# Reordered work in a three-phase kernel: when TensorE's products, transposes and projections are issued

**Profile.** One profiled execution on the slowest core, in us unless ns is written; L12 is line 12 of the kernel. 1 busy time (PEld: TensorE's weight loads), 2 busy tenths in 40 slices (PEclk: granted clock), 3 DMA queues, 4 the chain that ended last, 5 costly groups with the idle time before them and its releaser, 6 DMA issues. The chain is left out here.

```text
span 679.6 us, 22454 instructions
## 1 busy us (share of the span) xinstructions
PE 617.3 (91%) x7874; PEld 514.9 (76%) x7874; DVE 509.8 (75%) x1362; ACT 354.9 (52%) x902; POOL 313.1 (46%) x406
## 2 busy tenths in 40 slices
PE   1989898985899999999969999999999999999885
PEld 0777777774899999999847777777777777777663
DVE  3686767486466666666647988898888988889886
ACT  3463636443344444444455766657566576657442
POOL 1155565464840000000032676576666666667775
PEclk9999999997799999999979999999999999999997
DMA  9128282733534333333350104121240313112120
GB/s 293 68 86 291 103 292 93 262 117 133 164 115 121 112 122 117 118 109 124 117 186 2 34 19 146 44 86 28 65 126 19 95 27 87 35 27 86 34 66 32
DMA packets 60123, 71.39 MB, mean 105 GB/s; under 512 B 7612, under 2 KB 55068, under 8 KB 60028
## 3 DMA queue, kind: packets, MB, share of 16 engines
q1 hardware_dynamic: 50956, 52.61, 24.0%
q0 software_dynamic: 6656, 16.86, 7.7%
q10 hardware_dynamic: 2416, 0.59, 0.4%
HBM read 38.45 MB, written 31.59 MB: 103 GB/s over the span
## 5 line engine op out<-in xcount | busy, mean ns | idle before, releaser
L1746 POOL TENSOR_TENSOR tick_a<-lane 128x1 f32<-128x1 f32 x32 | 6.2, 194 | 149.1 <-POOLq L836 146.8
L1749 POOL DMA_INDIRECT yg<-d_grouped_y,from_row x64 | 62.4, 975 | 15.5 <-issue 11.6
L980 ACT ACTIVATE hb<-e_h 88x256 fp32r<-88x256 f32 x72 | 27.4, 380 | 52.7 <-PE e_h L955 52.7
L87 PE MATMUL e_up<-wb,xb 128*128 x144 | 53.4, 371 | 0.5 <-issue 0.5
L1012 DVE TENSOR_TENSOR h_sb<-e_up,silu 128x176 f32<-128x176 f32 x72 | 24.6, 342 | 36.3 <-ACT silu L975 36.3
L1558 ACT ACTIVATE with_mem<-a_ring 128x340 f32<-128x340 f32 x128 | 46.9, 449 | 6.4 <-PE a_ring L1402 6.4
L87 PE MATMUL e_y<-wd,hb 88*128 x146 | 48.8, 334 | 1.0 <-DVE hb L1019 1.0
L1774 POOL TENSOR_TENSOR mem_rows<-mem_rows 128x512 f32<-128x512 f32 x16 | 24.2, 1515 | 52.6 <-DVE mem_rows L1726 52.6
L1686 DVE TENSOR_TENSOR probs<-a_ring,causal 128x256 f32<-128x256 f32 x128 | 45.1, 415 | 3.3 <-remote 3.3
L88 PE MATMUL e_up<-wb,xb 128*128 x144 | 47.3, 328 | 0.0
L89 PE MATMUL e_up<-wb,xb 128*128 x144 | 47.2, 328 | 0.0
(11 more groups left out here) (300 smaller groups left out, 2051.6 us busy)
## 6 DMA issues: line engine op xcount, KB each, us to landing
xg<-d_rows SPq DMA_DIRECT2D x77, 128.0 KB, 2.0
d_grouped_y<-y_sb SPq DMA_DIRECT2D x73, 128.0 KB, 1.8
d_base<-xn_in SPq DMA_DIRECT2D x8, 512.0 KB
xn_in<-d_xn SPq DMA_DIRECT2D x4, 1024.0 KB
total<-d_base SPq DMA_DIRECT2D x8, 512.0 KB, 4.0
out<-total SPq DMA_DIRECT2D x7, 512.0 KB, 3.4
mem_rows<-in_w_up SPq DMA_DIRECT2D x4, 704.0 KB
v<-in_x_tok SPq DMA_DIRECT2D x2, 1024.0 KB
```

Of the source, the lines that this page charges most:

```text
L87: pe.matmul(out, a[0], b[0], start=start, stop=False)
L980: act.activation(hb[o][0][:, :, :], ps_h[o][0:FC, 0:2 * P].rearrange("p (k n) -> p k n", k=2), ACT.Copy).then_inc(s_hh, 1)
L1749: pool.indirect_dma_start(yg[tile % GATHERS][:, k, :], None, d["grouped_y"], bass.IndirectOffsetOnAxis(ap=c["from"][:, k, tile:tile + 1], ...
```

**Old kernel.**

| | before |
|---|---|
| median of three runs | 681.02 us |
| the profiled execution | 681.48 us, span 679.6 us |
| TensorE matmul busy | 617.3 us (91%) |
| VectorE busy | 509.8 us (75%) |
| ScalarE busy | 354.9 us (52%) |
| GpSimd busy | 313.1 us (46%) |
| TensorE busy from 200 to 300 us (expert phase) | 100.00 of 100 us |
| TensorE busy from 460 to 610 us (attention phase) | 146.19 of 150 us |

**Reference program.**

```python
x = L0_attn_hidden_states                     # (4, 1024, 256)
xn = layernorm(x)
return x + attn(xn) + ffn(xn)

def attn(x):                                  # 16 heads of 16
    q, k, v = x @ w_q.T, x @ w_k.T, x @ w_v.T
    sq = elu(q) + 1
    # coarse: sq on the sum of 4 memories; fine: on each of them, weighted by a softmax
    # e = sigmoid(relu(coarse @ eg_w1.T + eg_b1) @ eg_w2.T + eg_b2)
    memory_output = e * fine + (1 - e) * coarse
    local = causal_linear_attention(q, k, v)  # elu features, running state
    out = gate * memory_output + (1 - gate) * local
    return out @ w_o.T

def ffn(x):                                   # 8 experts of 176, two per token, one shared of 352
    cw = top2(softmax(x @ gate_weight.T))
    g = silu(x @ w_gate[e].T) * (x @ w_up[e].T)
    return sum_e(cw[:, e] * (g @ w_down[e].T)) \
        + (silu(x @ sw_gate.T) * (x @ sw_up.T)) @ sw_down.T
```

**Change tried.** In the token phase, `down` issues the products of pieces 2 and 0 for the first row tile of each of its two PSUM banks, and only then waits for the low half of piece 1. In the expert phase, the transposes of the hidden rows stand in front of the second layer, and VectorE makes the low half of the hidden rows before it copies the result. In attention, the q, k or v pieces that stood between the memory products (`norms`) and the weighted values (`values`) stand with the tile's first piece, in front of the output projection; transposes (`xT`) of that place stay; and `hidden` is issued ahead of `state`.

```diff
@@ -352,17 +352,23 @@
                         mm.then_inc(s_lgT, 1)
 
                     def down(s):
+
+                        def rows_by(j, f):
+                            return three(pe, ps_y[j // 2][:, (j % 2) * H:(j % 2 + 1) * H],
+                                         [hT[i][0:SF[f], HSLOT[s, f], j * P:(j + 1) * P] for i in range(2)],
+                                         [sd[i][0:SF[f], f, :] for i in range(2)], f == 2, f == 1)
+
+                        pe.wait_ge(s_hl, b * NB + 3 + 2 * s)
+                        for j in (0, 2):
+                            pe.wait_ge(s_base, b * 2 * NS + 2 * s + j // 2 - 1)
+                            for f in (2, 0):
+                                rows_by(j, f)
                         pe.wait_ge(s_hl, b * NB + 4 + 2 * s)
-                        for j in range(TS):
-                            if j % 2 == 0:
-                                pe.wait_ge(s_base, b * 2 * NS + 2 * s + j // 2 - 1)
-                            for f in range(len(SF)):
-                                mm = three(pe, ps_y[j // 2][:, (j % 2) * H:(j % 2 + 1) * H],
-                                           [hT[i][0:SF[f], HSLOT[s, f], j * P:(j + 1) * P] for i in range(2)],
-                                           [sd[i][0:SF[f], f, :] for i in range(2)],
-                                           f == 0, f == len(SF) - 1)
-                            if j % 2:
-                                mm.then_inc(s_y, 1)
+                        for j in (0, 2):
+                            rows_by(j, 1)
+                            for f in (2, 0, 1):
+                                mm = rows_by(j + 1, f)
+                            mm.then_inc(s_y, 1)
 
                     def early_rows():
                         pe.wait_ge(p_x, 16 * KC)
@@ -948,13 +954,14 @@
 
                 pe.wait_ge(s_ga[(u + 2) % UNROLL], 16 * (slot // UNROLL) + (16 if u < 2 else 32))
                 transposed((u + 2) % UNROLL, q)
-                down(at_dn, n, q)
 
                 pe.wait_ge(s_h, n)
+                pe.wait_ge(s_hl, n - 1)
                 for f in range(2):
                     mm = pe.transpose(ps_h[o][0:FC, f * P:(f + 1) * P], h_sb[o][:, f * FC:(f + 1) * FC],
                                       c["ident"][:, :])
                 mm.then_inc(s_hT, 1)
+                down(at_dn, n, q)
             down(at[0][1], SLOTS + 4, 0)
 
         @block.scalar
@@ -1014,10 +1021,10 @@
                     dve.wait_ge(s_xh, n + 3)
                     dve.tensor_tensor(xb[q][1][:, :, :], ps_x[q][:, 0:H].rearrange("p (k n) -> p k n", k=KC),
                                       xb[q][0][:, :, :].bitcast(F32), ALU.subtract).then_inc(s_xl, 1)
-                    result(n, q, it * 32 + 16 + (16 if u >= 2 else 0))
                     dve.wait_ge(s_hh, n)
                     dve.tensor_tensor(hb[o][1][:, :, :], ps_h[o][0:FC, 0:2 * P].rearrange("p (k n) -> p k n", k=2),
                                       hb[o][0][:, :, :].bitcast(F32), ALU.subtract).then_inc(s_hl, 1)
+                    result(n, q, it * 32 + 16 + (16 if u >= 2 else 0))
             result(SLOTS + 4, 0, SLOTS * 8 + 16)
 
             dve.wait_ge(s_tables, 1)
@@ -1122,6 +1129,8 @@
 
         keys_side, middle, end = there(keys_side), there(middle), there(end)
         ahead, behind = (there(x) for x in values_side)
+        in_front = [x for x in ahead if x[0] != "xT"]
+        ahead = [x for x in ahead if x[0] == "xT"]
         order += [("scores", b, t, j) for j in range(4)]
         if i > 1:
             order.append(("outT", *tiles[i - 2], 0))
@@ -1134,14 +1143,14 @@
             first = [("q", 1, 1, j) for j in range(KC)]
             order += first + parts(first, ".act") + parts(first, ".dve")
         order.append(("keys", b, t, 0))
-        order += keys_side
+        order += keys_side + in_front
         if i > 1:
             order.append(("oproj", *tiles[i - 2], 0))
-        order += late + middle + parts(keys_side, ".act")
-        order += [("state", b, t, 0), ("hidden", b, t, 0), ("fold", b, t, 0)]
+        order += late + middle + parts(keys_side + in_front, ".act")
+        order += [("hidden", b, t, 0), ("state", b, t, 0), ("fold", b, t, 0)]
         if i:
             order += [("fine", *tiles[i - 1], j) for j in range(KC)]
-        order += parts(keys_side, ".dve")
+        order += parts(keys_side + in_front, ".dve")
         if i + 1 < len(tiles):
             order += [("norms", *tiles[i + 1], j) for j in range(NB3)]
         if t == 0:
```

**Outcome.** Change in run time: +6.3%.

The changed kernel takes 724.61 us (median of ten runs, 720.15 to 726.75), against 681.43 us for the kernel before in the same sessions: a ratio of 1.0627 (95% interval 1.0600 to 1.0654). The prediction of 666 us, 657 to 675, and faster, was wrong.

A forecast was written before the change was run, and what follows sets the result against it. TensorE was taken to bound all three phases. From 681 us, 6 (token phase) and 11 (expert phase) came off, attention giving nothing: 664, stated as 666 us because part of the filled waits should come back elsewhere; range 657 to 675.

The forecast's parts named there:

- joined projections: Attention phase: joining two projection groups in about 20 tiles saves a slower first product, 0.50 against 0.40 us, giving 2 us.
- later memory products: Attention phase: memory products come some 1.5 us later and lose slack towards the next tile's transposes, taking back about 2 us.
- The rival that was named: Attention: later memory products make every tile wait 0.7 us for coarse rows, 22 us over 32 tiles, about 686 us; slower 0.06.
- filled waits: Token phase: twelve products that need only earlier pieces fill TensorE's seven waits, 7.8 us in all, giving about 6 us.
- Two turns a slot from transposes to products: Expert phase, 72 slots: one of two turns a slot goes, about 0.09 us each, 6.5 us in all.
- the hidden rows were to be ready earlier: Expert phase: transposes and the split of hidden rows run a stage ahead, giving some 0.07 us a slot, 5 us.

**Why the prediction was wrong.**

**The main cause.** The change put the second q, k or v piece in front of the output projection for TensorE, but one list orders all engines. VectorE, which works in order, had the sum with the output projection ahead of the weighted memory products, and now stood there for 35.2 us over the phase instead of 2.9. The same change put the second elu step ahead of the coarse rows, where it took 1.5 us in each of 13 tiles. Both delays meet in the 13 tiles behind a pair of q or k pieces: in most of them TensorE waits 0.9 us for the attended rows, 0.55 us for the coarse rows and some 0.7 us for a PSUM bank that VectorE has still to read, and then runs its projections at a granted clock of 0.50 to 0.69, about 1.5 us slower. That is 13 x (2.1 + 1.5) = 47 of the 52 us; the rest is not accounted for. With VectorE's order alone altered, weighted products ahead of that sum, the kernel took 678.3 us instead of 724.6.

**The step that failed.** For attention the prediction set a gain of 2 us for joined projections against 2 us for later memory products, "which leaves nothing from this phase". It followed what the new place of the projections delays in TensorE's line, and from there only the way of the memory products over ScalarE and VectorE. What stands on VectorE behind the output projection, which comes later too, the second elu step in front of the coarse rows, and the clock behind the waits were not in the sum. With attention's old order and the other phases changed the kernel took 672.7 us, so the phase cost 52 us, not 0.

**The rival that was named was not the cause.** The way to a slower kernel was said to be memory products that come 1.5 us later on TensorE, and a wait of 0.7 us for coarse rows in each tile. Waits for coarse rows did come (10.4 us in 13 waits), but from VectorE's line: in the run with VectorE reordered the memory products were as late, and TensorE waited 1.4 us for coarse rows.

**One delay was not enough.** Each of two repairs gave back most of the loss: VectorE's order 46 us, the second elu step moved back into the next tile 40 us (685.0 us), though that step took only 20 us over the phase and VectorE still stood 20.2 us at the sum. The two delays are not additive: each repair also brought the clock back, and the 19 us that projections at the lower clock had added in the 13 tiles fell to under 2 us. Waits lower the clock, and a slow clock delays the output projection for which VectorE stands. Filling two waits a tile with spare transposes brought 10 of the 13 tiles back to full clock, took the kernel to 705.3 us, and VectorE's standing from 35.2 to 20.4 us; so the clock makes up 16 to 19 us of the loss. How long a chain on VectorE a tile can bear before TensorE waits was not measured by itself.

The Trainium skill (TensorE: Matmul & The Clock Gate, HAM oscillation) describes a loop whose waits bring TensorE back to its lower clock in each round, with the price paid every time. The trace agrees: a granted clock of 0.50 to 0.69 behind the waits of each of the 13 tiles, in one of them 0.53 right behind a stretch with 1.57 of 3.20 us busy, and 0.87 to 0.93 over each 50 us from 390 to 640 us, against 1.00 before. No single wait ahead of these stretches was longer than 1.62 us.

**The token phase: size off.** The forecast was 6 us from filled waits. The waits fell from 7.8 to 0.6 us, but the last first-layer products of the phase start only 3.2 us sooner (152.7 instead of 155.9 us), and the experts' first products start at 174.1 instead of 173.3 us. TensorE's waits for the routing mask grew from 1.3 to 3.2 us meanwhile. Nothing of the gain reached the next phase; TensorE waits there for rows from memory, 6.0 us against 5.8 at the longest. What holds that boundary was not tested.

**The expert phase: as forecast.** Two turns a slot from transposes to products were to become one, and the hidden rows were to be ready earlier, 11 us together; from first to last product it went from 166.9 to 156.2 us, 10.7 us less. Where the turn went, the first product's distance to the next start fell from 0.25 to 0.17 us, and the hidden rows are ready 0.9 us early instead of 0.14. What each of the two gave was not measured apart.

**What to carry to other kernels.**

When one list orders several engines, follow a move through each engine's line: ask what stands behind the item that now comes later, and whether it needs it. Take for each engine the waits of a tile, and not its busy share: VectorE was 71% busy in the changed kernel and still set the pace once it stood in front of ready work. A circle of two engines that wait for each other grows when the waits lower TensorE's clock: here some 2.1 us of waits in a tile cost another 1.5 us behind them.

**What the hardware showed that was not expected.**

- Added work made a kernel faster: 11 spare transposes in each of 13 tiles, 724.6 to 705.3 us (16 us by the ratios), with the projections of 10 of these tiles back at full clock. In one of these tiles TensorE had waited 0.89, 0.55 and 0.68 us, and its clock was then granted at 0.53.
- The second elu step on VectorE took 1.51 to 1.53 us in all 13 tiles where the first took 0.69. In the tile looked at, GpSimd was adding rows at the same time (1.65 us, 579.34 to 580.99, and 1.07 us from 581.06). The first step overlaps GpSimd as well, for 0.5 us, so what decides it stays open. With the second step back in the next tile it took 0.68 us, so part of what that move gave back may be this slow run of it.
